# Expert matrices split per tile instead of per expert, and a narrower wait between tiles of neighbouring experts

### Which function is being tuned?

```python
def _layernorm(x, axis=-1, eps=1e-5): ...
x = normal(16, 512, 512, 1);  cls_tok (1, 1, 256);  8 experts, top 2, width 256

encoded = extract_patches(x, 8) + pos_emb           # 8x8 patches
restored = extract_patches(unpatch(encoded, 8, 512), 16)   # 16 x 1024 x 256
h = restored @ dense_w + dense_b
h = concatenate([cls, h], axis=1)                   # 16 x 1025 x 256

n = _layernorm(h)
Q, K, V = rope(n @ W_Q), rope(n @ W_K), n @ W_V
D = decay_mask(S, 0.96875)                          # causal, gamma ** (n - m)
h = h + (einsum('bqd,bkd->bqk', Q, K) * D[None]) @ V

tokens = _layernorm(h).reshape(-1, 256)             # 16400 tokens
probs = softmax(tokens @ router_w.T)
rw, re = top_k(probs, 2);  rw = rw / max(rw.sum(-1), 1e-12)
combine = zeros((N, 8)).at[arange(N)[:, None], re].set(rw)
out = tokens
for e in range(8):
    y = gelu(tokens @ w1[e] + b1[e], approximate=False) @ w2[e] + b2[e]
    out = out + combine[:, e:e + 1] * y
h = h + out.reshape(16, 1025, 256)
```

### What was edited?

1. `every`, `w1_sb` and the sixteen splits ahead of the first tile are gone. For each tile ScalarE rounds both raw matrices of its expert at once (`high_w`, 1024 values in each partition) into `w_hi`, and VectorE subtracts (`low_w`, 1024 values) into `w_lo`; both buffers go round in four. Both products read them at fixed offsets. The first product waits for both. `y_sb` gets memory of its own, since `raw` is now read to the end.
2. The first part keeps the fill counts of the expert regions after each half image (`keep_ends`). The table derives from them, for each change of expert, whether the last tile of one expert and the first of the next come from half images that don't overlap. Where they don't, GpSimd no longer waits for the tile just before; instead it waits ahead of every tile for the adds of the tile two back.
3. Padding tiles write in turn to two sets of spare output rows (`odd_rows`), so that neighbouring ones don't meet.

```diff
 ADDS = 16 * TILES
-PADS = 16 * (NX - MIN_X + 1 + E)
+PADS = 16 * (NX - MIN_X + 2 + -(-(NX - MIN_X) // 2) + E)
...
                              .rearrange("p (x e) -> p x e", e=E) for buf in (by_cos, by_sin))
+        short, early = (buf[:, 1, :, :].rearrange("p a n -> p (a n)")[:, 0:NB * E]
+                        .rearrange("p (x e) -> p x e", e=E) for buf in (by_cos, by_sin))
         expert_f = sb("expert_f", [P, NX])
...
         apart = sem("apart")
-        EARLY, LATE = 8 * 16, 12 * 16
+        EARLY, LATE = 8 * 16, 13 * 16
         ROUTE = 13
...
                     (before_sb[:, :, :], before), (rope_sb[:, :, :, :], rope), (mask_sb[:, :], mask),
-                    (steps_sb[:, :], steps), (numbers_sb[:, :], numbers), (adds_before_sb[:, :], adds_before))
+                    (steps_sb[:, :], steps), (numbers_sb[:, :], numbers), (adds_before_sb[:, :], adds_before),
+                    (odd_rows_sb[:, :, :], odd_rows))
             def load_x(i, j):
...
                              pad[:, :, :]).then_inc(pads_stored, 16)
-            sp.dma_start(out[TOKENS:TOKENS + W].rearrange("(p c) n -> p c n", p=P), pad[:, :, 0:D])\
-                .then_inc(pads_stored, 16)
+            for b in range(2):
+                sp.dma_start(out[TOKENS + b * W:TOKENS + (b + 1) * W].rearrange("(p c) n -> p c n", p=P),
+                             pad[:, :, 0:D]).then_inc(pads_stored, 16)
+            sp.wait_ge(pads_stored, 16 * (NX - MIN_X + 2))
+            sp.wait_ge(loaded, LATE)
+            for b in range(0, NX - MIN_X, 2):
+                tails = records[E * REGION + b * W:E * REGION + (b + 1) * W, AT_SHARE:REC]
+                sp.dma_start(tails.rearrange("(p c) n -> p c n", p=P), odd_rows_sb[:, :, :].bitcast(F32))\
+                    .then_inc(pads_stored, 16)
             for e in range(E):
...
                 dve.tensor_tensor(free[:, :], ranked[:, TILES, :], free[:, :], ALU.add).then_inc(placed, 1)
+            def keep_ends(i, j):
+
+                dve.wait_ge(placed, both(i, j))
+                dve.tensor_copy(ends[:, bass.ds(NJ * i + j, 1), :], free[:, :].unsqueeze(1))
+
             def places(turn_no, j):
...
                     places(both(i, j, -3), j)
+                    keep_ends(image(i, j, -2), j)
                     output_rows(image(i, j, -2), j)
...
             step(dve.tensor_tensor_scan(blocks_to[:, :], ones[:, :], blocks_of[:, :], 0.0, ALU.mult, ALU.add))
+            step(dve.tensor_scalar(last_at[:, :], blocks_of[:, :], float(W), -float(W), ALU.mult, ALU.add))
+            step(dve.tensor_scalar(full_at[:, :], starts_sb[:, :], float(W), None, ALU.add))
+            step(dve.memset(clear[:, :], 0.0))
+            steps_landed()
+            step(dve.tensor_tensor(last_at[:, :], last_at[:, :], starts_sb[:, :], ALU.add))
+            step(dve.tensor_tensor(short[:, :, :], ends[:, :, :], by_expert(full_at, NB), ALU.is_lt))
+            steps_landed()
+            step(dve.tensor_tensor(early[:, :, :], ends[:, :, :], by_expert(last_at, NB), ALU.is_le))
+            step(dve.tensor_reduce(first_block[:, :], short[:, :, :].rearrange("p n e -> p e n"), AX.X, ALU.add))
+            steps_landed()
+            step(dve.tensor_reduce(last_block[:, :], early[:, :, :].rearrange("p n e -> p e n"), AX.X, ALU.add))
+            steps_landed()
+            step(dve.tensor_tensor(clear[:, 1:E], first_block[:, 1:], last_block[:, :E - 1], ALU.is_lt))
+            step(dve.memset(clear[:, E:], 1.0))
+            steps_landed()
+            step(dve.tensor_tensor(clear_step[:, :], clear[:, 1:], clear[:, :E], ALU.subtract))
             steps_landed()
...
             steps_landed()
+            step(dve.tensor_tensor(past_blocks[:, :, :], past[:, :, :], by_expert(clear_step, NX), ALU.mult))
+            steps_landed()
+            step(dve.tensor_reduce(apart_x[:, :], past_blocks[:, :, :], AX.X, ALU.add))
             step(dve.tensor_tensor(skipped[:, :], numbers_sb[:, :], skipped[:, :], ALU.subtract))
...
             steps_landed()
-            step(dve.tensor_tensor(past[:, :, 0], real_expert[:, :], expert_f[:, :], ALU.is_equal))
+            step(dve.tensor_tensor(stays[:, 1:], stays[:, 1:], apart_x[:, 1:], ALU.max))
+            steps_landed()
             step(dve.tensor_tensor(stays[:, 1:], stays[:, 1:], has_round[:, 1:], ALU.mult))
-            steps_landed()
-            step(dve.tensor_tensor(stays[:, 1:], stays[:, 1:], past[:, 1:, 0], ALU.mult))
             steps_landed()
...
             return ctx.enter_context(nc.sbuf_tensor(name, shape, dt))
-        SIDE = 2 * KC * D
-        every = sb("every", [P, E, 2 * SIDE], F32R)
+        PAIR = 2 * KC * D
         b1_sb = sb("b1_sb", [P, E, KC])
         b2_sb = sb("b2_sb", [P, E, D])
-        w1_sb = sb("w1_sb", [P, 2, SIDE], F32R)
+        w_hi = sb("w_hi", [P, STEPS, PAIR], F32R)
+        w_lo = sb("w_lo", [P, STEPS, PAIR], F32R)
         share = sb("share", [P, STEPS, TILES])
...
         x_lo = sb("x_lo", [P, 2, KC, W], F32R)
-        y_sb = raw[:, 0:STEPS, :, :, :].rearrange("p o m k n -> p o (m k) n")
+        y_sb = sb("y_sb", [P, STEPS, TILES, D])
         y_full = sb("y_full", [P, TILES, D])
...
         apart = sem("apart_p2")
-        small_in, w_hi_done = sem("small_in"), sem("w_hi_done")
-        w_lo_done, w_lo_pool = sem("w_lo_done"), sem("w_lo_pool")
+        small_in, w_hi_done, w_lo_done = sem("small_in"), sem("w_hi_done"), sem("w_lo_done")
         x_loaded = [sem(f"records_in{n}") for n in range(STEPS)]
         t_mm, x_hi_done, x_lo_done = sem("t_mm"), sem("x_hi_done"), sem("x_lo_done")
-        w1_here, share_here = sem("w1_here"), sem("share_here")
+        share_here = sem("share_here")
         h_mm, gelu_done, g_hi_done, g_lo_done = sem("h_mm"), sem("gelu_done"), sem("g_hi_done"), sem("g_lo_done")
...
         added = [sem(f"added{n}") for n in range(STEPS)]
-        POOLS = 5
-
-        def w_lo(eng, n):
-
-            e, m = n // 2, n % 2
-            half = m * SIDE + KC * D
-            eng.wait_ge(w_hi_done, n + 1)
-            return eng.tensor_tensor(every[:, e, half:half + KC * D], raw[:, e, m, :, :].rearrange("p k n -> p (k n)"),
-                                     every[:, e, m * SIDE:half].bitcast(F32), ALU.subtract)
+        def part(buf, j, m, k):
+
+            return buf[:, j, (m * KC + k) * D:(m * KC + k + 1) * D]
         def hidden(j):
...
                 o = j % 2
-                pe.wait_ge(w1_here, own(i, j))
+                pe.wait_ge(w_hi_done, own(i, j))
+                pe.wait_ge(w_lo_done, own(i, j))
                 pe.wait_ge(x_hi_done, 2 * own(i, j))
...
                 wait(pe, g_lo_done, 2 * own(i, j, -2))
-                w = w1_sb[:, o, :].rearrange("p (h k n) -> p h k n", h=2, k=KC)
                 for f in range(KC):
...
                     for k in range(KC):
-                        for h, x in ((1, x_hi), (0, x_lo), (0, x_hi)):
-                            mm = pe.matmul(hidden(j)[:, f, :], w[:, h, k, f * P:(f + 1) * P], x[:, o, k, :],
+                        for w, x in ((w_lo, x_hi), (w_hi, x_lo), (w_hi, x_hi)):
+                            mm = pe.matmul(hidden(j)[:, f, :], part(w, j, 0, k)[:, f * P:(f + 1) * P], x[:, o, k, :],
                                            start=(n == 0), stop=(n == 3 * KC - 1))
...
                 o = j % 2
-                e = expert(pe, i, j)
                 pe.wait_ge(g_lo_done, 2 * own(i, j))
...
                     for k in range(KC):
-                        for x, h in ((g_hi, 1), (g_lo, 0), (g_hi, 0)):
-                            part = SIDE + (h * KC + k) * D
-                            w = every[:, bass.ds(e, 1), part:part + D].rearrange("p a n -> p (a n)")
-                            mm = pe.matmul(dst, x[:, o, k, c * P:(c + 1) * P], w, start=(n == 0),
+                        for x, w in ((g_hi, w_lo), (g_lo, w_hi), (g_hi, w_hi)):
+                            mm = pe.matmul(dst, x[:, o, k, c * P:(c + 1) * P], part(w, j, 1, k), start=(n == 0),
                                            stop=(n == 3 * KC - 1))
...
             transposes(0, 0)
-            pe.wait_ge(w_lo_done, 2 * E - POOLS)
-            pe.wait_ge(w_lo_pool, POOLS)
             transposes(0, 1)
...
                     act.activation(x_hi[:, j % 2, k, :], pair[0][:, k, :], ACT.Copy).then_inc(x_hi_done, 1)
-            def take_w1(i, j):
+            def high_w(i, j):
                 e = expert(act, i, j)
-                wait(act, h_mm, 2 * own(i, j, -2))
-                act.sem_inc(apart, 1)
-                act.activation(w1_sb[:, j % 2, :], every[:, bass.ds(e, 1), 0:SIDE].rearrange("p a n -> p (a n)")
-                               .bitcast(F32), ACT.Copy).then_inc(w1_here, 1)
+                wait(act, y_mm, 2 * own(i, j, -STEPS))
+                wait(act, w_lo_done, own(i, j, -STEPS))
+                act.activation(w_hi[:, j, :], raw[:, bass.ds(e, 1), :, :, :].rearrange("p a m k n -> p (a m k n)"),
```

(57 more changed lines are left out.)

### What did one profiled run look like?

One profiled execution on the slowest core, in us unless ns is written; L12 is line 12 of the kernel. 1 busy time (PEld: TensorE's weight loads), 2 busy tenths in 40 slices (PEclk: granted clock), 3 DMA queues, 4 the chain that ended last, 5 costly groups with the idle time before them and its releaser, 6 DMA issues. The chain is left out here.

```text
span 1668.1 us, 30350 instructions
## 1 busy us (share of the span) xinstructions
PE 1449.6 (87%) x8806; PEld 1273.0 (76%) x8807; DVE 1091.5 (65%) x2921; ACT 686.2 (41%) x1269; POOL 1105.3 (66%) x883
## 2 busy tenths in 40 slices
PE   6999999999999999999999994588989898898871
PEld 5788888788788788787888883577877777787861
DVE  4777877878777787787787784544545455455550
ACT  1222321322222222222223221676878787787760
POOL 3446666666766666665666666257878787778775
PEclk8999998999899899998998996799999999999995
DMA  7211221211211211211211114467878787778764
GB/s 275 100 58 70 71 76 65 74 68 65 78 65 64 88 61 59 90 65 52 90 65 67 63 54 174 150 116 130 152 130 143 139 139 142 134 131 139 138 99 51
DMA packets 96482, 166.53 MB, mean 100 GB/s; under 512 B 13072, under 2 KB 72640, under 8 KB 96064
## 3 DMA queue, kind: packets, MB, share of 16 engines
q0 software_dynamic: 53824, 73.47, 24.8%
q1 hardware_dynamic: 42624, 92.65, 17.0%
HBM read 66.97 MB, written 99.11 MB: 100 GB/s over the span
## 5 line engine op out<-in xcount | busy, mean ns | idle before, releaser
L1427 POOL DMA_INDIRECT out<-raw,row_of x288 | 444.6, 1544 | 162.2 <-issue 87.0
L1257 PE MATMUL pair<-every,g_hi 128*128 x1152 | 240.3, 300 | 66.6 <-DVE y_full L1385 65.8
L1057 POOL DMA_INDIRECT records<-rec,place_of x256 | 250.5, 979 | 69.3 <-issue 61.4
L1257 PEld LDWEIGHTS pair<-every,g_hi 128*128 128x128 f32 x1152 | 196.4, 203 | 91.7 <-issue 91.1
L1238 PE MATMUL pair<-x_hi,w_sb 128*128 128x512 f32 x576 | 198.7, 406 | 0.0
L1376 DVE TENSOR_TENSOR g_lo<-pair,g_hi 128x512 fp32r<-128x512 f32 x144 | 92.8, 686 | 135.4 <-ACT g_hi L1309 135.4
L1257 PE MATMUL pair<-every,g_lo 128*128 x576 | 170.6, 296 | 0.0
L584 ACT ACTIVATE v_sb<-pair 128x512 f32<-128x512 f32 x64 | 38.3, 599 | 309.8 <-PE pair L371 309.8
L725 DVE TENSOR_TENSOR by_cos<-pair,rope_sb 128x1024 f32<-128x1024 f32 x64 | 78.4, 1225 | 120.7 <-PE pair L371 120.6
L584 ACT ACTIVATE kt_sb<-pair 128x512 f32<-128x512 f32 x64 | 34.7, 595 | 292.5 <-PE pair L441 292.5
L1318 ACT ACTIVATE raw<-y_full,share 128x256 f32<-128x256 f32 x288 | 122.9, 497 | 75.3 <-DVE y_full L1385 75.3
(11 more groups left out here) (159 smaller groups left out, 3627.6 us busy)
## 6 DMA issues: line engine op xcount, KB each, us to landing
x_in<-records SPq DMA_DIRECT2D x72, 544.0 KB, 4.2
x_sb<-x_fm SPq DMA_DIRECT2D x32, 512.0 KB, 3.3
out<-r_sb SPq DMA_DIRECT2D x32, 512.0 KB, 3.0
records<-pad SPq DMA_DIRECT2D x15, 544.0 KB, 4.8
out<-raw,row_of POOLq DMA_INDIRECT x288
records<-rec,place_of POOLq DMA_INDIRECT x258, 2.2
raw<-w SPq DMA_DIRECT2D x16, 256.0 KB, 5.6
rope_sb<-rope SPq DMA_DIRECT2D x1, 2048.0 KB, 8.1
```

Source lines behind the costliest of these rows:

```text
L1057: pool.indirect_dma_start(records, bass.IndirectOffsetOnAxis(ap=place_of[:, j, n, c:c + 1], axis=0), rec[:, j, c, :], None).then_inc(scatt ...
L1257: mm = pe.matmul(dst, x[:, o, k, c * P:(c + 1) * P], w, start=(n == 0), stop=(n == 3 * KC - 1))
L1427: pool.indirect_dma_start(out, bass.IndirectOffsetOnAxis(ap=row_of[:, j, c:c + 1], axis=0), y_sb[:, j, c, :], None, compute_op=ALU.add).th ...
```

### How fast was the old version?

| | |
|---|---|
| time, median of 3 | 1667.19 us (1667.14 to 1668.29) |
| the profiled execution's own time | 1669.91 us |
| its span | 1668.1 us |
| busy: PE, DVE, ACT, POOL | 1449.6, 1091.5, 686.2, 1105.3 us |
| granted TensorE clock, mean | 0.92 |
| first add of the second part starts | 1079.44 us |
| last add starts | 1660.81 us |

### Did it help?

Run time went up by 1.7%.

The changed kernel takes 1695.85 us (median of 4, 1692.8 to 1699.54) against 1667.74 us before: the ratio is 1.0167, 95% interval 1.014 to 1.0194. It is 28 us slower.

The account below looks back on a forecast made before the run. POOL stops being the bound; loops through VectorE's subtraction give about 8.05 us per tile. First add 1077, 71 tiles x 8.05 = 571, last adds 7, landing and end 5 to 6: 1660; predicted 1659 us, range 1632 to 1686.

Parts of the forecast that it names:

- the second ring: Loop of TensorE's first product, waiting for the subtraction, then its row of products, transposes, rounding and ScalarE's split: about 8.1 us per tile.
- the sum: Second part: first add at about 1077, 71 tiles x 8.05 = 571, last adds 7, landing and end 5 to 6: 1660 us.
- The narrower waits: POOL's waits for adds at changes of expert and padding tiles, about twelve of some 3 us net: 37 us freed.
- The start: Before the first add: 5 us saved by fewer splits, some 3 given back to table, extra copies and first subtraction; about 1077.
- The price of the subtraction: VectorE's 128x1024 subtraction once per tile, priced by a TENSOR_TENSOR of 1225 ns: 1.15 to 1.25 us, expert load hidden under it.
- The first round of four tiles: POOL's waits at the first four hand-overs, one each, were said to stay; all 71 tiles were reckoned at 8.05 us.
- The ring through the first product: TensorE's first product waits for the subtraction; products, transposes, rounding and ScalarE's split close a loop of about 8.1 us per tile.
- VectorE's own ring: VectorE's loop from share copy to share copy, 6.7 us before, becomes 7.9 us with the subtraction.
- The adverse case of 1692 us: If register loads round the subtraction aren't hidden and VectorE's loop comes to 8.5 us, the time is about 1692 us.

### Why was the prediction wrong?

The main cause of the measured outcome: the subtraction of the expert's matrices, 1.23 us a tile on VectorE, was put into a ring of engines that had under 1 us to spare, right ahead of the product that needs it. A ring here is a set of engines that wait for each other in turn, once per tile: subtraction, first product, Gelu, rounding, low part, share copy, next subtraction. It grew to 8.5 us a turn, past GpSimd's 7.4 us of adds, and the tile rate went from 7.94 us (old waits included) to 8.36 us: 67 x 0.43 = 28.7 us, against 28.3 us by which the profiled spans differ. The prediction had this mechanism, GpSimd no longer the bound and two rings through the subtraction, but forecast 1659 us, 8 us faster than before, where 1695.85 was measured; the step that failed is the second ring. It was closed over the transposes, the rounding of the records and ScalarE's copy, at 8.1 us a tile; the one that binds runs from the first product over Gelu, the low part and the share copy, at 8.5. Besides, the sum gave the first four tiles the same rate. Moved into time in which VectorE idled, the same subtraction left the kernel at 1644.07 us, 52 us faster.

- **The narrower waits, said to free about 37 us at no cost: right.** Alone they gained 35 us (1634.51 against 1669.36 us), and the wait for the tile two back shows no idle time beyond the usual 0.30 us.
- **The start, 5 us saved and 3 given back: right in sum.** The first add came at 1077.53 us instead of 1079.44, where 1077 was forecast. The two terms by themselves were not measured; with the split per tile alone the first add came at 1077.47, with the narrower waits alone at 1080.95.
- **The price of the subtraction, 1.15 to 1.25 us: right**, 1232 ns measured, and the register load behind it was hidden, as assumed: add_b2 follows with no gap in most turns.
- **The first round of four tiles: left out of the sum.** The prediction named its waits as ones that stay, then reckoned 71 tiles at one rate. From the first tile's add to the fifth's the changed kernel takes 45.5 us, 11.4 a tile; at 8.05 that is 13 us too little.
- **The ring through the first product, put at 8.1 us a tile: the wrong path back to the subtraction, and too short.** ScalarE's copy, by which it was closed, was done 6.5 us before the subtraction that reads it (1324.47 against 1331.01), and no subtraction between 1100 and 1600 us waited for it. The ring that binds is 8.5 us (median of the turns, and 8.48 in a stretch where no add is lengthened). The first product was put into VectorE's own ring by making it wait for the subtraction: behind the one of 1322.56 the product starts 0.34 us behind the end of the subtraction, and then the second half of Gelu waits 0.55 us for it, which the prediction's 7.9 us for VectorE's ring left out; and the register load ahead of the subtraction left VectorE idle for 0.76 us on average (43.9 us in 58 turns), where 0.63 was assumed. With the split done one tile earlier the product waits for no subtraction, and the kernel took 1677.93 us, 18 us less.
- **VectorE's own ring, put at 7.9 us: not shown.** With the split one tile earlier, a turn took 8.1 us, also where VectorE no longer waited for adds; how much of that are adds that held it is open.
- **TensorE's clock: left out.** At 1400.35 us, where the granted clock averages 0.64, the twelve matmuls of a first product take 4.60 us instead of 3.05 while single ones lengthen from 0.39 to 0.63 us; five such stretches of 4.2 to 4.6 us lie in the chain between 1125 and 1600 us, some 7 us beyond 3.05 together. In the changed kernel GpSimd stood for 3.91 us at 1414.41 behind one of them. The clock doesn't explain the loss: between 1123 us and the last tile the kernel before was granted less (0.94 of full speed against 0.98), but there no first product took over 3.3 us, and none of its adds waited for results. The rate exceeded the forecast by 0.31 us in 67 tiles, 21 us, and the clock is about a third of it.
- **The adverse case of 1692 us was near the measured time for the wrong reason.** It was laid to register loads that aren't hidden and to a turn of 8.5 us on VectorE alone; the turn is 8.5 us, but through the first product.

The terms account for the miss: 13 us of the first round and 21 us of the rate are 34 of the 37 us between 1659 and 1696 us. That the sum leaves out the first four tiles' waits says nothing of the change, since the kernel before has them too (44.0 us from the first to the fifth tile's add against 45.5); what turned a gain into a loss is the longer ring.

A second effect wasn't foreseen. An add on GpSimd that starts while VectorE subtracts the matrices is held until behind the subtraction's end: 41 of the adds of the changed kernel are over 1.7 us, 35 us together beyond 1.55. It was not what bound the changed kernel: one share copy of VectorE waited for adds behind the fifth tile, and six turns without any held add took 8.48 us each. With the split one tile earlier it was the bound in the first part (8.16 us between two held adds of 2.28 us); later in that run neither engine waits for the other, and the bound is open. Where the subtraction stands in VectorE's idle time, held adds leave 0.17 us a tile (7.56 against 7.39 us without per-tile subtraction).

Not tried: the subtraction on another engine, and a subtraction placed both in the idle time and one tile earlier.

### What carries over to other kernels?

Half-busy engines that wait for each other in turn form a ring, and its length, not the busy share, says what room there is; follow one turn through the timeline, from an instruction to its next copy, before adding work. New work that isn't urgent belongs where its engine waits, and a tile ahead of its reader: the place in the order was worth 52 us here, with the work unchanged. Time the first round on its own, since a rate taken from the steady part does not hold there, and count the halves of a change apart: here one half gained 35 us alone, and the other cost 61 on top of it.

### What did the runs show of the hardware?

- An indirect DMA of GpSimd that starts during VectorE's subtraction of the matrices, both inputs of which lie in SBUF, is held. In the changed kernel the add of 1322.97 ends at 1325.20, 1.41 us after the end of the subtraction at 1323.79; in the one that splits a tile earlier 1322.71 + 2.28 = 1324.99, 1.42 us after 1323.57. An add alone takes 1.55 us. All 41 held adds of the changed kernel started 0.05 to 0.55 us behind the subtraction's start and ended 1.42 to 1.44 us behind its end. Six that started 0.01 to 0.04 us behind it took 1.55 us, and there the subtraction took 1.27 to 1.30 instead of 1.23. One that began 0.5 us ahead of a subtraction was not longer, nor was the subtraction: the add of 1398.40 took 1.55 us, with a subtraction of 1.23 us from 1398.93. Subtractions that read one input from PSUM hold nothing: the add of 1325.51 began inside the one of x_lo from 1324.90 and took 1.55 us. The Trainium skill, "SBUF — State Buffer", section "SBUF: two separate sides", says that VectorE with two SBUF inputs, against a GpSimd operation that reads SBUF, and GpSimd take a shared port pair as an exclusive lock for a whole instruction, and that the other then blocks. The traces agree for the adds that start 0.05 us or more inside a subtraction, but not for a lock that an add keeps for its whole time, as the subtraction of 1398.93 shows. The Trainium skill, "SBUF — State Buffer", section "Who interferes with whom", reports a probe in which such an operation of VectorE stalled no DMA of GpSimd; the runs here differ, and they decide for this case.
- The hold goes the other way too, for a part of the add: VectorE's copy of 128x4 values, usually 0.16 us, took 0.48 us at 1321.66, with an add running since 1321.12, and ended 1.02 us after that add's start. In the changed kernel all 36 such copies that began 0.55 to 0.8 us after an add's start took 0.24 us or more and ended 1.02 to 1.05 us after it; the 26 that began in its first 0.5 us took 0.16 or 0.17 us. That the add held them is read from these times alone.
- TensorE's matmuls of 512 columns took 0.39 us at most times and 0.63 us in stretches of a few us, in which they start 0.43 instead of 0.23 us apart; the granted clock shows it, here for the changed kernel over two windows of 4.7 us, the first with a slow first product and the second with an ordinary one (the clock is the figure behind POOL's). A mean of 0.64 of the full 2.4 GHz over the first stretch fits a drop to the 1.2 GHz level for most of it. Both products followed an idle time of TensorE of 1.7 to 1.8 us, so that wait alone doesn't bring it about; what does stays open.

```profile
1400.30:1405.00 4.70, 4.66 (x14) 3.70 (x15) 2.24 (x4) 2.79 (x6) 3.06 (x2) 0.64 0.70 164
1410.30:1415.00 4.70, 4.61 (x27) 4.09 (x28) 2.69 (x5) 4.01 (x9) 0.79 (x2) 1.00 0.64 146
```
